# A feature-interaction kernel (two CIN layers and a tower): three layer 1 steps of a tile as split float32r products, layer 0 squares kept in PSUM

**Profile.** How to read it: one execution, slowest core, us unless ns; L and a number is a source line. 1 busy time by engine, 2 the same in 40 slices (tenths; PEclk the granted TensorE clock), 3 DMA queues, 4 the chain that set the end, 5 groups by cost and what they waited for, 6 DMA issues and landing times.

```text
span 850.5 us, 9141 instructions
## 1 busy us (share of the span) xinstructions
PE 786.7 (92%) x2546; PEld 442.3 (52%) x2546; DVE 631.0 (74%) x512; ACT 356.5 (42%) x539; POOL 513.1 (60%) x400
## 2 busy tenths in 40 slices
PE   1028999999999999999999999999999999999997
PEld 1015555555655555555655555555655555555554
DVE  3017788886887789886987788877887889876683
ACT  0026444444545444445544444454544444444411
POOL 6767724777767756787567766777567763333210
PEclk9559999999999999999999999999999999999999
DMA  6019988998899988898799978998888977998771
GB/s 195 7 34 258 248 239 221 224 237 203 203 238 229 245 202 215 226 233 206 213 239 234 237 190 216 226 236 228 213 230 206 246 208 207 224 232 225 239 196 35
DMA packets 70926, 177.41 MB, mean 209 GB/s; under 512 B 22542, under 2 KB 27918, under 8 KB 70775
## 3 DMA queue, kind: packets, MB, share of 16 engines
q1 hardware_dynamic: 60919, 174.57, 77.4%
q0 software_dynamic: 9984, 2.58, 4.4%
HBM read 174.43 MB, written 2.63 MB: 208 GB/s over the span
## 4 chain that ended last, share of the span: by engine, by line
PE 92%; POOL 4%; issue 2%; ACT 1%; DMA 0%; DVE 0%; ACTq 0%; DVEq 0%
PE psum L759 61%; PE psum L769 10%; PE psum L741 6%; PE psum L776 5%; POOL rows L427 4%; PE psum L716 2%; PE psum L734 2%; PE psum L792 2%; PE psum L724 2%; PE psum L784 1%; PE psum L688 1%; DMA rows<-tbl_dram,ids_now 0%; ACT squares L613 0%; ACT zh L614 0%; DMA ids_now<-ids_dram 0%
## 5 line engine op out<-in xcount | busy, mean ns | idle before, releaser
L759 PE MATMUL psum<-products,w 128*128 128x512 f32 x1216 | 550.9, 592 | 2.1 <-DVE products L499 2.1
L499 DVE TENSOR_TENSOR products<-products,psum 128x1024 f32<-128x1024 f32 x320 | 376.5, 1217 | 26.0 <-DMA products<-x_dram 20.3
L427 POOL DMA_INDIRECT rows<-tbl_dram,ids_now x312 | 312.6, 1002 | 111.7 <-issue 88.1
L759 PEld LDWEIGHTS psum<-products,w 128*128 128x128 f32 x1216 | 230.0, 189 | 228.4 <-issue 201.4
L432 POOL TENSOR_TENSOR zl<-squares,zh 128x1024 fp32r<-128x1024 f32 x84 | 200.3, 2385 | 185.3 <-ACT zh L614 185.0
L613 ACT ACTIVATE squares<-psum 128x1024 f32<-128x1024 f32 (+1 forms) x128 | 117.3, 917 | 85.0 <-PE psum L741 84.5
L516 DVE TENSOR_TENSOR zh<-products,zh 64x512 fp32r<-64x512 f32 x32 | 72.4, 2263 | 85.5 <-ACT zh L620 85.3
L614 ACT ACTIVATE zh<-psum 128x1024 fp32r<-128x1024 f32 (+1 forms) x128 | 117.1, 915 | 0.0
L741 PE MATMUL psum<-xsel,sel 104*128 104x512 f32 (+1 forms) x224 | 111.2, 567 | 1.9 <-DVE xsel L489 1.9
L638 ACT ACTIVATE maps<-psum 128x512 f32<-128x512 f32 x32 | 19.1, 597 | 179.7 <-PE psum L759 169.4
L769 PE MATMUL psum<-zh,w0h 128*128 128x512 f32 x192 | 81.6, 425 | 0.4 <-ACT zh L614 0.4
(11 more groups left out here) (48 smaller groups left out, 339.1 us busy)
## 6 DMA issues: line engine op xcount, KB each, us to landing
products<-x_dram SPq DMA_DIRECT2D x320, 256.0 KB, 4.8
products<-x_dram SPq DMA_DIRECT2D x640, 128.0 KB, 5.0
rows<-tbl_dram,ids_now POOLq DMA_INDIRECT x312
x_dram<-xrows SPq DMA_DIRECT2D x32, 80.0 KB
w<-w_dram SPq DMA_DIRECT2D x1, 1280.0 KB, 10.6
top<-top_dram SPq DMA_DIRECT2D x2, 512.0 KB, 10.5
squares<-w0a_dram SPq DMA_DIRECT2D x1, 448.0 KB, 3.3
products<-w0b_dram SPq DMA_DIRECT2D x1, 448.0 KB, 4.0
```

Source lines behind the costliest of these rows:

```text
L427: pool.indirect_dma_start(rows[:, f * DIM:(f + 1) * DIM], None, tables[f], bass.IndirectOffsetOnAxis(ap=ids_now[:, f:f + 1], axis=0)).then ...
L499: dve.tensor_tensor(to, to, hid[:, tile % 2:tile % 2 + 1, :].to_broadcast([P, PAIR, COLS]), ALU.mult).then_inc(multiplied, 1)
L759: ins = pe.matmul(acc[tile % 2], w1[:, c + n, :], products[:, prod(e), n * COLS:(n + 1) * COLS], start=(opens(e) and n == 0), stop=(closes ...
```

**Old kernel.**

| what | value |
|---|---|
| time, median of 3 runs | 852.92 us (852.73 to 854.11) |
| the profiled execution's own time | 852.34 us |
| its span in the profile | 850.5 us |
| PE (TensorE matmuls) busy | 786.7 us, 92% |
| DVE (VectorE) busy | 631.0 us, 74% |
| POOL (GpSimd) busy | 513.1 us, 60% |
| ACT (ScalarE) busy | 356.5 us, 42% |
| mean granted TensorE clock | 0.972 |
| chain that ended last | PE 92%, POOL 4%, issue 2%, ACT 1% |

**Reference program.**

```
# e: (1024, 39, 16), 39 table rows for each of 1024 samples; batch B, fields F0 = 39, D = 16, L = 128
z0 = einsum('bid,bjd->bdij', x0, x0).reshape(B, D, F0 * F0)
cur0 = relu(einsum('bdk,kl->bld', z0, W0))            # layer 0
next_h, direct0 = split(cur0, 2, axis=1)               # 64 maps each
z1 = einsum('bid,bjd->bdij', x0, next_h).reshape(B, D, F0 * 64)
cur1 = relu(einsum('bdk,kl->bld', z1, W1))            # layer 1
z = sum(concatenate([direct0, cur1], axis=1), axis=-1)
h = concatenate([z, dense_ctx], axis=1)
h = relu(h @ W_top1 + b_top1)                          # 208 -> 512
h = relu(h @ W_top2 + b_top2)                          # 512 -> 256
y = h @ W_top3
```

**Modification.**

- Three layer 1 steps of a tile (`V`), from the fourth tile on, become split products: ScalarE rounds the product to float32r, GpSimd takes the low half, and TensorE runs three float32r matmuls for each chunk. `W`, the same with the low half by VectorE, is written but not in any list.
- The low half of the single field (`H`) goes from VectorE to GpSimd and to a buffer of its own.
- Layer 0 (`0`, `R`): ScalarE writes the high half to SBUF first and the float32 square over the sum in the PSUM slot; VectorE takes the low half from there, and the slot is free for the next fill only then. The `squares` buffer goes.
- The order of events changes, R opens the accumulator of layer 0, the low matmuls come at other lags, `products` has 10 buffers and the halves 8 and 7, and the sums over dimensions go to fixed places in the list. The set-up splits the weights of the three steps once (not shown).

```diff
@@ -55,36 +55,44 @@
-TILE_EVENTS = "FF0F0H0RFFTFFFF"
-FIRST_EVENTS = "FFZFZHZRFFTFFFF"
+
+TILE_EVENTS = "FVR0F0V0FHTVFFF"
+FIRST_EVENTS = "FFR0F0F0FHTFFFF"
 FIRST_TILES = 3
 TOWER_AT = {1: (12, "M"), 2: (8, "N")}
-AHEAD = {"F": 0, "H": 0, "0": 1, "Z": 1, "R": 1, "T": 2}
-LAYER0, LAYER1, SPLITS, TOWER = "0ZR", "FH", "0ZRH", "MNY"
-HEAD_EVENTS = [("T", 0)] + [("Z", 0)] * 2 + [("T", 1), ("Z", 0), ("R", 0)] + [("-", None)] * 3
+AHEAD = {"F": 0, "H": 0, "V": 0, "W": 0, "0": 1, "R": 1, "T": 2}
+LAYER0, LAYER1, SPLIT1, WHOLE, TOWER = "0R", "FHVW", "HVW", "0HVW", "MNY"
+HEAD_EVENTS = [("T", 0), ("R", 0), ("0", 0), ("0", 0), ("T", 1), ("0", 0)] + [("-", None)] * 3
 TAIL_EVENTS = [("-", None)] * 6 + [(k, BLOCKS - 1) for k in TOWER]
 RING = 4
 XRING = 2
 XSEL = 2
 SLOTS = 2
-NSPLIT = 5
-NSQ = 4
-NPROD = 8
+NSPLIT = 8
+NLOW = 7
+NPROD = 10
 FILL_LEAD = 3
 MULT_LEAD = 4
 ACT_LEAD = 2
+ROUND_LEAD = 3
 LOW_LEAD = 1
-LOW_LAG = 2
+LOWP_LEAD = 2
+LAG0 = 3
+LAG1 = 2
 SPREAD_LEAD = 6
 STORE_LAG = 3
 RELU_LAG = 3
 SUM_LAG = RELU_LAG + 3
+DIRECT_PARTS, DIRECT_LAST = [(2, 4), (2, 6)], (3, 1)
+CUR_PARTS, CUR_LAST = [(3, 3), (3, 5)], (0, 2)
+
+
...
@@ -196,7 +204,8 @@
-               "splits": SPLITS, "steps1": LAYER1, "native": "FH", "rounds": "H", "low_v": "ZRH", "low_p": "0"}
+               "splits": LAYER0 + SPLIT1, "whole": WHOLE, "splits0": LAYER0, "splits1": SPLIT1, "steps1": LAYER1,
+               "native": "FH", "rounds": SPLIT1, "low_v": "0RW", "low_p": "HV"}
     upto = {}
     for name, kinds in counted.items():
...
         def wait_low(engine, e, i):
 
-            if events[e][0] == "0":
+            if events[e][0] in "HV":
                 engine.wait_ge(low_p, through("low_p", e, i))
             else:
                 engine.wait_ge(low_v, through("low_v", e, i))
...
         def wait_read(engine, e, i):
 
             if events[e][0] == "F":
                 engine.wait_ge(native_done, through("native", e, i))
+            elif events[e][0] in "VW":
+                wait_low(engine, e, i)
             else:
-                engine.wait_ge(split_done, through("splits", e, i))
+                wait_split(engine, e, i)
...
@@ -427,14 +466,25 @@
                 pool.indirect_dma_start(rows[:, f * DIM:(f + 1) * DIM], None, tables[f],
                                         bass.IndirectOffsetOnAxis(ap=ids_now[:, f:f + 1], axis=0)).then_inc(gathered, 16)
 
-            def low0(e, i):
-                pool.wait_ge(squared, through("steps0", e, i))
-                pool.tensor_tensor(zl[:, half(e), :], squares[:, sq(e), :], zh[:, half(e), :].bitcast(F32),
+            def low1(e, i):
+                was = user_before(e, "whole", NLOW)
+                if was is not None:
+                    wait_split(pool, was, i)
+                pool.wait_ge(rounded, through("rounds", e, i))
+                pool.tensor_tensor(zl[:, lo(e), :], products[:, prod(e), :], zh[:, half(e), :].bitcast(F32),
                                    ALU.subtract).then_inc(low_p, 1)
 
+            def low_last(e, i):
+                was = user_before(e, "whole", NLOW)
+                if was is not None:
+                    wait_split(pool, was, i)
+                pool.wait_ge(rounded, through("rounds", e, i))
+                pool.tensor_tensor(zl[:, lo(e), 0:COLS], products[:, prod(e), COLS:WIDE],
+                                   zh[:, half(e), 0:COLS].bitcast(F32), ALU.subtract).then_inc(low_p, 1)
...
-                if kind_of(e + LOW_LEAD) == "0":
-                    low0(e + LOW_LEAD, i)
+                if kind_of(e + LOWP_LEAD) == "H":
+                    low_last(e + LOWP_LEAD, i)
+                if kind_of(e + LOWP_LEAD) == "V":
+                    low1(e + LOWP_LEAD, i)
...
             def low0(e, i):
+                was = user_before(e, "whole", NLOW)
+                if was is not None:
+                    wait_split(dve, was, i)
                 dve.wait_ge(squared, through("steps0", e, i))
-                dve.tensor_tensor(zl[:, half(e), :], squares[:, sq(e), :], zh[:, half(e), :].bitcast(F32),
-                                  ALU.subtract).then_inc(low_v, 1)
+                dve.tensor_tensor(zl[:, lo(e), :], slot_of(e).rearrange("p a b -> p (a b)"),
+                                  zh[:, half(e), :].bitcast(F32), ALU.subtract).then_inc(low_v, 1)
 
             def low_rest(e, i):
                 dve.wait_ge(squared, through("steps0", e, i))
                 to = zh[REST_AT[2]:ROWS_R, half(e), 0:COLS]
-                dve.tensor_tensor(to, squares[REST_AT[2]:ROWS_R, sq(e), 0:COLS], to.bitcast(F32),
+                dve.tensor_tensor(to, slot_of(e)[REST_AT[2]:ROWS_R, 0, :], to.bitcast(F32),
                                   ALU.subtract).then_inc(low_v, 1)
...
@@ -533,29 +590,31 @@
 
             def slots_of(e, i):
                 b, at = place_of(e)
-                if kind_of(e + MULT_LEAD) in tuple(LAYER1):
-                    multiply(e + MULT_LEAD, i)
-                if kind_of(e + LOW_LEAD) == "Z":
+                if kind_of(e + LOW_LEAD) == "0":
                     low0(e + LOW_LEAD, i)
                 if kind_of(e + LOW_LEAD) == "R":
                     low_rest(e + LOW_LEAD, i)
-                if kind_of(e + LOW_LEAD) == "H":
+                if kind_of(e + LOW_LEAD) == "W":
...
@@ -603,25 +667,25 @@
             def square(e, i):
                 act.wait_ge(filled, through("fills", e, i))
-                was = user_before(e, "steps0", NSQ)
-                if was is not None:
-                    wait_low(act, was, i)
-                if upto["splits"][e] > NSPLIT:
-                    act.wait_ge(split_done, through("splits", e, i) - NSPLIT)
+                wait_halves(act, e, i)
                 r, n = (ROWS_R, 1) if events[e][0] == "R" else (P, PAIR)
                 src = slot_of(e)[0:r, 0:n, :].rearrange("p a b -> p (a b)")
-                act.activation(squares[0:r, sq(e), 0:n * COLS], src, ACT.Square)
-                act.activation(zh[0:r, half(e), 0:n * COLS], src, ACT.Square).then_inc(squared, 1)
+                act.activation(zh[0:r, half(e), 0:n * COLS], src, ACT.Square).then_inc(high0_ready, 1)
+                act.activation(src, src, ACT.Square).then_inc(squared, 1)
+
+            def round_high(e, i):
+                act.wait_ge(multiplied, through("steps1", e, i))
+                wait_halves(act, e, i)
+                act.copy(zh[:, half(e), :], products[:, prod(e), :]).then_inc(rounded, 1)
 
             def round_last(e, i):
                 act.wait_ge(multiplied, through("steps1", e, i))
-                if upto["splits"][e] > NSPLIT:
-                    act.wait_ge(split_done, through("splits", e, i) - NSPLIT)
+                wait_halves(act, e, i)
                 act.copy(zh[:, half(e), 0:COLS], products[:, prod(e), COLS:WIDE]).then_inc(rounded, 1)
...
-                if kind_of(e + ACT_LEAD) == "H":
-                    round_last(e + ACT_LEAD, i)
+                if kind_of(e + ROUND_LEAD) == "H":
+                    round_last(e + ROUND_LEAD, i)
+                if kind_of(e + ROUND_LEAD) in ("V", "W"):
+                    round_high(e + ROUND_LEAD, i)
...
                     elif of in LAYER0:
-                        pe.wait_ge(squared, through("steps0", was, i))
+                        wait_low(pe, was, i)
...
             def high0(e, i):
                 _, tile, c = events[e]
-                wait_acc(e, i)
-                pe.wait_ge(squared, through("steps0", e, i))
+                pe.wait_ge(high0_ready, through("steps0", e, i))
                 for n in range(PAIR):
                     for w in (w0h, w0l):
                         pe.matmul(acc[tile % 2], w[:, c + n, :], zh[:, half(e), n * COLS:(n + 1) * COLS],
-                                  start=(opens(e) and n == 0 and w is w0h), stop=False)
+                                  start=False, stop=False)
 
             def low0(e, i):
                 _, tile, c = events[e]
                 wait_low(pe, e, i)
                 for n in range(PAIR):
-                    ins = pe.matmul(acc[tile % 2], w0h[:, c + n, :], zl[:, half(e), n * COLS:(n + 1) * COLS],
-                                    start=False, stop=False)
-                ins.then_inc(split_done, 1)
+                    ins = pe.matmul(acc[tile % 2], w0h[:, c + n, :], zl[:, lo(e), n * COLS:(n + 1) * COLS],
+                                    start=False, stop=(closes(e) and n == PAIR - 1))
+                ins.then_inc(split0_done, 1)
 
             def rest0(e, i):
 
+                _, tile, c = events[e]
+                wait_acc(e, i)
+                wait_low(pe, e, i)
+                pe.matmul(acc[tile % 2], w0h[0:ROWS_R, c, :], zh[0:ROWS_R, half(e), 0:COLS],
+                          start=True, stop=False).then_inc(split0_done, 1)
+
+            def last1(e, i):
+
+                tile = events[e][1]
+                wait_low(pe, e, i)
```

(164 more changed lines are left out.)

**Estimate beforehand.** The prediction took TensorE to bound the kernel, busy for all 100.00 us of a middle stretch. From 852.9 us it took 87 x 0.31 = 27 us, giving 825.9, and added about 1 us for waits: 827 us, in 821 to 842.

**Outcome.** Run time went up by 5.0%.

The changed kernel takes 894.17 us (median of 4 runs, 892.47 to 899.86) against 852.83 us for the kernel before beside it: a ratio of 1.0496, 95% interval 1.0447 to 1.0545. It is 5% slower; 827 us were forecast.

A forecast was written before the change was run, and what follows sets the result against it.

The forecast's parts named there:

- What a split step saves: Layer 1 on TensorE: a split step takes 1.41 us instead of 1.72 us, 0.31 us less, 27 us over 87 steps.
- That the busy shares leave room for new waits to be small: VectorE, ScalarE, GpSimd per tile: about 83%, 60%, under 90% busy, none fills up; about 1 us added for new waits.
- VectorE's 83%: VectorE's forecast busy share in tiles of some 23.5 to 24 us, with three PSUM subtractions gained and one low half lost.
- The other side: Layer 0 PSUM slots held until VectorE subtracts; TensorE waits over 1 us per tile for fills, near 858 us; slower 0.08.

**Why the prediction was wrong.**

The main cause of the 5%: the changed kernel puts ScalarE and VectorE into a ring through their queues. VectorE's low half of one layer 0 step waits for ScalarE's square; the multiply of a split step stands behind that low half; ScalarE's rounding of the split step waits for the multiply; and ScalarE's square of the next layer 0 step, which TensorE needs, stands behind the rounding. With the multiply put ahead of the low half in VectorE's list, and nothing else, the kernel takes 840.1 us where the changed kernel takes 894.2 us. With ScalarE's squares put ahead of the rounding, and nothing else, it takes 848.2 us. In both, TensorE's 36.2 us of waits for the high half of layer 0 are gone. The profiled executions of the changed kernel and of the one with the multiply ahead lie 55.4 us apart: these 36.2 us, 10.7 us less of waiting for the rounding and for the tower's slot, and 8.7 us less busy time of TensorE (764.9 against 773.6 us) account for it; why the busy time was longer was not followed up.

- **What a split step saves: right.** The forecast was 0.31 us for each step that goes from four float32 passes to six float32r matmuls. With the multiply ahead of the low half, a block of four tiles with 12 such steps takes 93.74 us where it took 97.34 us: 3.60 us, 0.30 us for each step.
- **That the busy shares leave room for new waits to be small: the step that failed.** The forecast read that VectorE, ScalarE and GpSimd each had their time for the new work (83%, 60%, under 90% of a tile) and added 1 us for waits. They had it: in 100 us of the middle of the changed kernel VectorE is busy for 73%, ScalarE for 56% and GpSimd for 69%. (VectorE's 83% doesn't come out of the forecast's own terms: 81% of a 24.3 us tile, three times 1.22 us more and 2.26 us less make 21.1 us, 88 to 90% of 23.5 to 24 us. With the multiply ahead 79% were measured, so the outcome doesn't hang on it.) But a busy share says nothing of an operation that is ready and stands behind another that waits. The price was not 1 us but 8.3 us for each block (102.08 us against 93.74 us), more than twice what the split steps save in it, and 54 us over the run.
- **The other side was seen, its mechanism was not.** The prediction named a PSUM slot held until VectorE has subtracted, with fills coming late, and 858 us. With the three split steps made plain float32 again, and the slots held as in the changed kernel, the kernel takes 860.6 us and TensorE is full in the middle, a block at 97.47 us. Slots held longer cost next to nothing there (97.34 us before); in the changed kernel, behind the first tiles, only the tower's fill waits for a slot, 6.7 us in all, and most of that went with the ring (1.2 us were left with the multiply ahead). VectorE's low half did matter, but as what the multiply stands behind.
- **Which parts it takes: several at once.** The order of VectorE's list alone, in the kernel before, where only two small low halves stand on VectorE in most tiles, changes nothing (852.4 us). Low halves of layer 0 on VectorE without split steps leave the middle as it was. Only together with the rounding of split steps on ScalarE does the order close the ring.
- **The start was left out.** The forecast had no term for it. Without split steps the change costs 7.5 us against the kernel before, all of it in the first tiles. By the trace of that run, which starts the sixth tile's transposes 8.0 us late, up to 5.4 us of it come through GpSimd's queue: the low half of the single field waits 19.6 us in its queue for its rounding, in front of the gathers of the second block, whose last one is issued at 124.2 us where it was 106.75 us, and VectorE waits 4.7 us for the rows. The other 2.7 us are there before that wait. No run undid either alone.

Together: 853 - 27 + 7.5 = 833.5 us without the ring. With the multiply ahead 840.1 us were measured, so 6.6 us are left over, and the ring's price, 54.1 us, is the rest of the 894.2 us. In the trace of that run a few single tiles take longer than the others, the longest 30.0 us where the same tile of another block takes 27.8 us. There GpSimd stands still for 5.4 us ahead of a gather, waiting for nothing that the profile shows, and TensorE then waits 1.9 us for a low half of GpSimd. GpSimd makes this stop ahead of its 114th and its 227th gather in all six profiled kernels, for 2.3 to 6.9 us. In the kernel before no wait of TensorE follows it; the split steps put work that TensorE needs behind it. What the stop is, and what holds the other long tiles, stays open.

The Trainium skill, Perfetto Trace Analysis, says under Per-engine timelines (Tensor Engine Instruction) that VectorE, ScalarE and GpSimd are "strict FIFO". The traces agree: behind the low half the multiply stayed in VectorE's queue through 2.01 us of idle time, and once it stood ahead it ran while ScalarE was still squaring.

**What to carry to other kernels.**

Before work is moved between engines that run from lists in order, follow one item round the lists, not only the load of each: write down for each queue what stands ahead of it, and look for a path that leaves a queue and comes back to it ahead of something that another engine needs. Where such a path exists, put the operation whose inputs come early ahead of the one that must wait for its neighbour; here this order was worth 54 us without one instruction less. And a queue that also issues prefetches, as GpSimd's gathers here, should get no operation that waits long ahead of them.

**What the runs showed of the hardware that was not expected.**

The small subtractions on VectorE became much cheaper by reading PSUM. With both inputs in SBUF the low half of the rest rows (12x512) took 1820 ns on average in the kernel before; with one input in PSUM it takes 689 ns, never more than 691 ns:

```profile
L510 DVE TENSOR_TENSOR zh<-squares,zh 12x512 fp32r<-12x512 f32 x32 | 58.2, 1820 | 1.0
L565 DVE TENSOR_TENSOR zh<-psum,zh 12x512 fp32r<-12x512 f32 x32 | 22.1, 689 | 73.0 <-ACT psum L674 73.0
```

In the kernel before, the 64x512 low half of the single field, 2263 ns on average, ended just behind the GpSimd subtraction that it overlapped (timeline of the kernel before):

```profile
415.60 2.39 POOL L432 TENSOR_TENSOR zl<-squares,zh 128x1024 fp32r<-128x1024 f32 x1 [1.54 <-ACT zh L614]
416.06 2.48 DVE L516 TENSOR_TENSOR zh<-products,zh 64x512 fp32r<-64x512 f32 x1 [1.36 <-ACT zh L620]
```

GpSimd's ended at 417.99 us and VectorE's at 418.54 us, 0.55 us later. At 126.42 us, with no GpSimd subtraction near, the same operation took 0.69 us. With one input in PSUM the overlap costs nothing: in the changed kernel 20 of the 32 subtractions of the rest rows overlap one of GpSimd, and all take 689 to 691 ns. One of them:

```profile
455.41 2.37 POOL L474 TENSOR_TENSOR zl<-products,zh 128x1024 fp32r<-128x1024 f32 x1
456.72 0.69 DVE L565 TENSOR_TENSOR zh<-psum,zh 12x512 fp32r<-12x512 f32 x1 [1.74 <-ACT psum L674]
```

The Trainium skill, SBUF — State Buffer, under "SBUF: two separate sides", describes a shared pair of ports that a VectorE operation with two SBUF inputs and a GpSimd operation hold in turn, each for its whole length; the two rows of the kernel before agree.
